# Windowed channel sums by float32r matmuls instead of scans, in a local-norm kernel

## What was changed

From duo 34 on both pairs of U and D are computed on TensorE. ScalarE copies U, multiplied by the inverse variance, into a float32r tile (the high part); VectorE subtracts that from the scaled U and keeps the difference as a second float32r tile (the low part). D is summed from both parts, with an unscaled float32r band as moving, whose column ranges are widened to even bounds. What made the channel sums (GpSimd's two operations, ScalarE's square of the line, VectorE's scans, the scale by group) goes.

```diff
+EVEN_SPAN = [(a - a % 2, b + b % 2) for a, b in SPAN]
+EVEN_AT = [sum(b - a for a, b in EVEN_SPAN[:j]) for j in range(CHUNKS + 1)]
...
+FIRST_IN_PARTS = DUOS + 2
+PART_RING = 2
...
 def square_xc(n):
...
-    own = own_pairs(n) * PCOLS
-    nc.scalar.activation(xc2_of(n)[:, 0:own], xc_of(n)[:, 0:own], ACT.Square).then_inc(xc2_ready, 1)
+    nc.scalar.activation(xc2_of(n), xc_of(n), ACT.Square).then_inc(xc2_ready, 1)
...
 def keep_u(n):
     act.wait_ge(u_ready, n + 1)
     if n >= U_RING:
         act.wait_ge(d_ready, n - U_RING + 1)
...
+    for j in range(CHUNKS):
+        ins = nc.scalar.activation(chunk_of(part(0, n), j), U[:, :, 128 * j:128 * (j + 1)], ACT.Copy,
+                                   scale=inv_var[:, j:j + 1])
+    ins.then_inc(us_ready, 1)
...
+def box20_of_parts(bank, n, pair_ready):
+    for i in range(DUO):
+        for j, (first, end) in enumerate(EVEN_SPAN):
+            at = i * PCOLS + 128 * j
+            for k in range(len(parts)):
+                mm = nc.tensor.matmul(bank[:, i, first:end], part(k, n)[:, at:at + 128],
+                                      plain_b20[:, EVEN_AT[j]:EVEN_AT[j + 1]], start=j == 0 and k == 0,
+                                      stop=j == CHUNKS - 1 and k == len(parts) - 1, skip_group_check=True)
+        if pair_ready and i == 0:
+            mm.then_inc(pair_ready, 1)
+    return mm
...
 def box_u(n):
...
-    box5(U, xc2_of(n), b5d, own_pairs(n), second).then_inc(u_ready, 1)
+    if in_parts(n - 1):
+        pe.wait_ge(low_ready, nth_in_parts(n - 1) + 1)
+    box5(U, xc2_of(n), b5d, DUO, second).then_inc(u_ready, 1)
...
 def sum_d(n):
...
-    mm = box20(d_bank(n), u[:, n % U_RING, :], batch(n), own_pairs(n), tail_d_ready if in_tail(n) else None)
-    if summed(n):
-        k = nth_summed(n)
-        pe.wait_ge(of_20_ready, k + 1)
-        mm = nc.tensor.matmul(d_bank(n)[:, 1, 0:PCOLS], b5d[:, :], of_20[k % SUM_RING], start=True, stop=True)
+    pair_ready = tail_d_ready if in_tail(n) else None
+    if in_parts(n):
+        pe.wait_ge(low_ready, nth_in_parts(n) + 1)
+        if n == FIRST_IN_PARTS:
+            pe.wait_ge(bands_ready, 2)
+        mm = box20_of_parts(d_bank(n), n, pair_ready)
+    else:
+        mm = box20(d_bank(n), u[:, n % U_RING, :], batch(n), DUO, pair_ready)
     mm.then_inc(d_ready, 1)
...
+def keep_low(n):
+    dve.wait_ge(us_ready, n + 1)
+    for j in range(CHUNKS):
+        ins = nc.vector.scalar_tensor_tensor(chunk_of(part(1, n), j), U[:, :, 128 * j:128 * (j + 1)],
+                                             inv_var[:, j:j + 1], chunk_of(part(0, n), j), ALU.mult, ALU.subtract)
+    ins.then_inc(low_ready, 1)
...
 def quotient(n, arrived, behind_t1=None, before_ratio=None):
-    if summed(n + 2):
-        sum_windows(n + 2)
...
     if before_ratio:
         before_ratio()
+    if in_parts(n + BOX_AHEAD) and n + BOX_AHEAD < TOTAL:
+        keep_low(n + BOX_AHEAD)
```

More of the change, by code:

```diff
@@ L6 @@
 F32 = mybir.dt.float32
+F32R = mybir.dt.float32r
 ALU = mybir.AluOpType
@@ L110, in window_ratio_kernel @@
         xc = sb("xc", [128, XC_RINGS[0], DCOLS])
+        parts_at = [nc.sbuf_base - 4 * XC_RINGS[0] * DCOLS]
         u = sb("u", [128, U_RING, DCOLS])
@@ L113, in window_ratio_kernel @@
         ratio = sb("ratio", [128, RATIO_RINGS[0], DCOLS])
+        parts_at.append(nc.sbuf_base - 4 * RATIO_RINGS[0] * DCOLS)
+        parts = [nc.alloc_sbuf_tensor_at(f"parts{i}", [128, PART_RING, DCOLS], F32R, offset=at)
+                 for i, at in enumerate(parts_at)]
         duos_of = lambda slot, slots: xs[:, slot * STEP:(slot + slots) * STEP, :].rearrange("p r c -> p (r c)")\
@@ L119, in window_ratio_kernel @@
         b20 = sb("b20", [128, SPANS])
+        plain_b20 = ctx.enter_context(nc.sbuf_tensor("plain_b20", [128, EVEN_AT[CHUNKS]], F32R))
         b20_r = [sb("b20_r", [128, SPANS]), b20]
         mean_c = sb("mean_c", [128, PAIR, C])
-        averager = [sb(f"averager{b}", [128, 128]) for b in range(BATCH)]
+        averager = [sb("averager", [128, 128])]
         c1_row = u[:, 0, 0:W]
@@ L156, in window_ratio_kernel @@
         offsets_ps = offsets_wide_ps[:, :, 0:COEFS]
[L158 to L169, removed]
+        late_averager = xs[:, SUM_SLOT * STEP, 0:128]
         first_loaded = sem("first_loaded")
@@ L194, in window_ratio_kernel @@
         inv_ready = sem("inv_ready")
[L195 to L202, removed]
+        late_var_folded = sem("late_var_folded")
+        plain_b20_ready = sem("plain_b20_ready")
+        low_ready = sem("low_ready")
         added = [sem(f"added{i}") for i in range(ADD_RING)]
@@ L265, in slot, with in_parts, nth_in_parts, part @@
             return t if t < HALF else RAW + t - HALF
[L267 to L271, removed]
+        def in_parts(n):
+            return FIRST_IN_PARTS <= n
+        def nth_in_parts(n):
+            return n - FIRST_IN_PARTS
+        def part(i, n):
+            return parts[n % PART_RING][:, i, :]
+        def chunk_of(flat, j):
+            return pairs(flat)[:, :, 128 * j:128 * (j + 1)]
         def accumulated(n):
@@ L289, in nth_pair @@
             return (n - TOTAL + TAIL) * DUO + i + 1
-        def own_pairs(n):
-            return 1 if summed(n) else DUO
         def added_of(n):
@@ L449, in _ @@
             pool.wait_ge(pool_own, own[0])
-            nc.gpsimd.memset(averager[1][:, :], 1.0 / (WEIGHTS[1] * 128)).then_inc(bands_ready, 1)
+            nc.gpsimd.memset(plain_b20[:, :].bitcast(F32), 0.0).then_inc(pool_own, 1)
+            pool.wait_ge(pool_own, own[0] + 1)
+            for j, (first, end) in enumerate(SPAN):
+                at = EVEN_AT[j] + first - EVEN_SPAN[j][0]
+                ins = nc.gpsimd.tensor_copy(plain_b20[:, at:at + end - first], b20[:, SPAN_AT[j]:SPAN_AT[j + 1]])
+            ins.then_inc(bands_ready, 1)
             def centre(n):
@@ L493, in finish @@
                   .then_inc(out_ready, 1)
-            def normalise(n):
-                k = nth_summed(n)
[L498 to L523, removed]
             pool.wait_ge(first_loaded, 16)
@@ L534, in _ @@
                     finish(n)
-                    clear_sums()
+                    pool.wait_ge(n_ready, (SUM_SLOT + 1) * STEP_DUOS)
+                    nc.gpsimd.memset(late_averager, 1.0 / (WEIGHTS[1] * 128)).then_inc(bands_ready, 1)
                     for j in range(len(LATE_SETS)):
@@ L540, in _ @@
                     centre(m)
[L541 to L544, removed]
                 if m != DUOS:
                     finish(n)
-                if m == FIRST_SUMMED:
-                    normalise(m)
         @block.scalar
@@ L591, in keep_u @@
                     act.wait_ge(d_ready, n - U_RING + 1)
-                own = own_pairs(n)
-                nc.scalar.activation(pairs(u[:, n % U_RING, :])[:, 0:own, :], in_bank(U)[:, 0:own, :], ACT.Copy)\
-                  .then_inc(us_ready, 1)
+                if not in_parts(n):
+                    nc.scalar.activation(pairs(u[:, n % U_RING, :]), in_bank(U), ACT.Copy).then_inc(us_ready, 1)
+                    return
+                if n == FIRST_IN_PARTS + 1:
+                    act.wait_ge(out_ready, DUOS)
+                for j in range(CHUNKS):
+                    ins = nc.scalar.activation(chunk_of(part(0, n), j), U[:, :, 128 * j:128 * (j + 1)], ACT.Copy,
+                                               scale=inv_var[:, j:j + 1])
+                ins.then_inc(us_ready, 1)
             def square_s(n):
@@ L675, in _ @@
                     square_box(n - 1 + BOX_AHEAD)
-                    act.wait_ge(group_var_ready, 1)
-                    nc.scalar.activation(root_ps, dev_sum[:, :], ACT.Abs_reciprocal_sqrt)
-                    nc.scalar.activation(mean_sum[:, :], dev_sum[:, :], ACT.Abs_reciprocal_sqrt).then_inc(root_ready, 1)
                 if n + BOX_AHEAD < TOTAL:
@@ L684, in _ @@
                     square_xc(n + SQUARE_AHEAD)
-                if summed(n + SQUARE_AHEAD):
-                    square_line(n + SQUARE_AHEAD)
                 if n not in (MEAN_AT, VAR_AT):
@@ L735, in box_s @@
                 if n == VAR_AT + BOX_AHEAD:
-                    pe.wait_ge(group_var_ready, 1)
-                if n == VAR_AT + BOX_AHEAD + 1:
-                    pe.wait_ge(root_refined, 1)
+                    pe.wait_ge(late_var_folded, 1)
                 box5(S, xc_of(n), b5).then_inc(s_ready, 1)
@@ L792, in average_late_means @@
                 pe.wait_ge(mean_sum_ready, 1)
-                return nc.tensor.matmul(mean_ps[1], averager[1][:, :], mean_sum[:, :], start=True, stop=True)
+                pe.wait_ge(bands_ready, 3)
+                return nc.tensor.matmul(mean_ps[1], late_averager, mean_sum[:, :], start=True, stop=True)
             def average_squares(b):
@@ L802, in average_squares @@
                                           start=True, stop=True)
-                if b:
-                    by_group = ssq_c[:, 0, :].rearrange("p (g c) -> p g c", g=GROUPS)
```

(33 more changed lines are left out.)

## The computation

```python
g = (v - mean) / sqrt(var + 1e-5)          # 32 groups of 6 channels, per batch
s = box_sum(g, w, 5)                       # 5 columns
num = box_sum(s * s, c, 20)                # 20 channels
d = box_sum(box_sum(g * g, w, 5), c, 20)
out = x + nan_to_num(num / (d * c1), nan=1)   # c1: columns of the window inside the row
```

## The kernel as it stood

| | |
|---|---|
| time, median of 3 runs | 360.67 us (360.63 to 360.88) |
| profiled execution: own time, span | 360.62 us, 358.4 us |
| PE, PEld busy in the span | 96%, 93% |
| DVE, ACT, POOL busy in the span | 88%, 76%, 72% |
| share of the chain that ended last: PE | 77% |
| 211.60 to 340.00 us (128.40 us): PE, DVE, ACT, POOL busy | 128.40, 121.20, 97.75, 113.47 us |

### Its profile

The page is one execution under the profiler, slowest core; times in us unless marked ns, Lnnn a source line. Parts: engine busy times, 40 slices in busy tenths (PEclk is TensorE's granted clock), DMA queues, the critical chain, the costliest instruction groups (busy, mean ns, idle before and its releaser), DMA issues.

```text
span 358.4 us, 7717 instructions
## 1 busy us (share of the span) xinstructions
PE 344.2 (96%) x2810; PEld 333.8 (93%) x2810; DVE 316.3 (88%) x663; ACT 271.4 (76%) x407; POOL 258.2 (72%) x203
## 2 busy tenths in 40 slices
PE   3999989999999999999999999999999999999993
PEld 3999979999999999999999999999999999999993
DVE  1999985666899999899999899999999999999986
ACT  1555548989899999999965777777777777777772
POOL 5000027697888888888868799899888888888753
PEclk9999999999999999999999999999999999999999
DMA  7999600279899996222221127776657776666684
GB/s 239 327 327 327 191 2 0 91 218 275 277 283 275 286 278 217 98 90 90 88 90 42 49 90 176 177 176 153 158 136 174 178 176 164 157 165 162 159 209 134
DMA packets 68565, 61.84 MB, mean 173 GB/s; under 512 B 1200, under 2 KB 66736, under 8 KB 68528
## 3 DMA queue, kind: packets, MB, share of 16 engines
q1 hardware_dynamic: 66240, 50.14, 45.2%
q0 software_dynamic: 2016, 11.01, 15.5%
q10 hardware_dynamic: 272, 0.20, 0.2%
HBM read 25.17 MB, written 25.17 MB: 140 GB/s over the span
## 4 chain that ended last, share of the span: by engine, by line
PE 77%; ACT 5%; DVE 2%; issue 1%; POOL 1%; POOLq 0%; DVEq 0%; ACTq 0%
PE N L711 24%; PE U L702 17%; PE S L702 13%; PE D L711 13%; PE D L769 5%; PE S L711 5%; ACT xs L612 2%; ACT xc L576 1%; ACT q L630 1%; ACT u L593 1%; POOL xs L480 1%; DVE ratio L876 0%; POOLq L104 0%; ACT b_r L664 0%; DVE xs L1034 0%
## 5 line engine op out<-in xcount | busy, mean ns | idle before, releaser
L702 PE MATMUL S<-b,xs 128*128 128x128 f32 x564 | 72.1, 278 | 5.8 <-DMA xs<-x 5.7
L492 POOL TENSOR_TENSOR xs<-xs,ratio 128x768 f32<-128x768 f32 x32 | 58.4, 1825 | 24.5 <-DVE ratio L1023 24.5
L702 PEld LDWEIGHTS S<-b,xs 128*128 128x128 f32 x564 | 68.2, 194 | 6.0 <-issue 5.7
L1015 DVE SCALAR_TENSOR_TENSOR N<-N,q 128x768 f32<-128x768 f32 x62 | 59.4, 958 | 2.0 <-PE N L711 1.2
L472 POOL TENSOR_TENSOR xs<-xs,mean_c 128x768 f32<-128x768 f32 x31 | 60.7, 1957 | 0.0
L472 POOL TENSOR_TENSOR xc<-xs,mean_c 128x768 f32<-128x768 f32 x31 | 56.7, 1830 | 2.2 <-PE U L702 2.2
L630 ACT ACTIVATE q<-D 128x768 f32<-128x768 f32 x48 | 38.9, 810 | 24.6 <-PE D L769 13.7
L636 ACT ACTIVATE q<-q 128x768 f32<-128x768 f32 x62 | 52.3, 844 | 2.0
L711 PE MATMUL N<-b_r,xs 128*128 128x138 f32 (+2 forms) x384 | 52.4, 285 | 0.3 <-DVE ratio L1023 0.2
L711 PE MATMUL N<-b,xs 128*128 128x138 f32 x372 | 50.0, 283 | 0.0
L711 PEld LDWEIGHTS N<-b_r,xs 128*128 128x128 f32 x384 | 48.4, 190 | 1.1 <-issue 0.9
(11 more groups left out here) (119 smaller groups left out, 645.7 us busy)
## 6 DMA issues: line engine op xcount, KB each, us to landing
out<-xs SPq DMA_DIRECT2D x30, 768.0 KB, 3.9
xs<-x SPq DMA_DIRECT2D x18, 768.0 KB, 5.1
xs<-x SPq DMA_DIRECT2D x7, 1536.0 KB, 15.1
xs<-xs POOLq DMA_DIRECT2D x14, 768.0 KB, 5.8
out<-xs SPq DMA_DIRECT2D x2, 384.0 KB, 3.6
out<-xs SPq DMA_DIRECT2D x3, 192.0 KB, 2.0
out<-xs ACTq DMA_DIRECT2D x1, 192.0 KB, 2.6
```

What stands on the lines that cost most here:

```text
L492: nc.gpsimd.tensor_tensor(x_flat(n), x_flat(n), ratio_of(n), ALU.add)\
L702: mm = nc.tensor.matmul(bank[:, i, chunk], rows[:, at:at + 128], weights[:, :], start=True, stop=True)
L1015: nc.vector.scalar_tensor_tensor(in_bank(N), in_bank(N), TINY, pairs(q[:, n % Q_RING, :]), ALU.add, ALU.mult).then_inc(t2_ready, 1)
```

## Expected

It took the loop over VectorE's subtraction to bound the kernel: a duo goes from 4.83 to about 5.15 us, 9 us over 28 duos, with 1.3 more and about 1.0 back elsewhere; 361 + 9 = 370 us, range 363 to 383.

## On the chip

Slower: a run takes 5.4% more time than it did.

The kernel after takes 380.12 us (median; 379.83 to 380.55 in 4 runs) against 360.69 us before: a ratio of 1.0537, 95% interval 1.0522 to 1.0551, so 19.4 us slower. The profiled execution of after took 380.55 us, its span is 378.7 us.

The account below looks back on a forecast made before the run.

Parts of the forecast that it names:

- TensorE sets the pace of duos 34 to 63, and relieving VectorE is worth nothing: Duos 34 to 63: TensorE's issue fills 4.83 us; removing VectorE's two scans gains nothing unless TensorE gets less to do.
- U for both pairs costs 0.66 us more a duo: TensorE, U taken for both pairs again: 0.66 us more per duo.
- The two duos between: Duos 32 and 33, with the old full D and now a full U: 1.3 us more.
- A float32r matmul costs half to a whole float32 record: D's 12 float32r matmuls on TensorE: 0.73 us at half a record each, 1.45 at a whole one.
- The bounds, 0.73 to 1.45 us for D: D per duo on TensorE; with 4.13 us for U, N and S, TensorE's sum is 4.86 to 5.58.
- this loop of U, N, t2 and subtraction: Next duo's U waits for VectorE's subtraction behind t2, which waits for N: 5.15 us a duo, S and D hidden beside.
- The mis-sized term: VectorE's subtraction of the high part: three third-size operations, about 0.33 us apart and 0.42 alone, 1.07 us together.
- The forecast's five terms: The loop per duo: U 1.34, N 1.61, t2 0.9, subtraction 1.07, semaphores and weight load some 0.25 us; stated as 5.15.
- The last two duos give back 1.0 us: The last two duos have no U and give back about 1.0 us.
- A whole record for each float32r matmul makes it 382 us: D on TensorE, side case: each float32r matmul costs a whole record, and the kernel takes 382 us.
- Float32r below half a record brings 4.80 us a duo or less, and 359.5 us: Rival: also the subtraction ends before S and D; 4.80 us a duo or less, about 359.5 us; faster 0.06.
- the forecast's own terms: Whole kernel: from 361 us, the change over 28 duos, 1.3 more for duos 32 and 33, about 1.0 back at the end.

## Review

### Why the prediction was wrong in size

The direction was right: slower, because TensorE sets the pace and gets more to do. The size was half of what came: 9 us were forecast and 19.4 measured. The main cause of the 19.4 us is TensorE's work per duo (4 rows): 5.46 us instead of 4.82, over 28 duos 18.0 us. U (the 5-column sums of the square) of the second pair adds 0.68, and the new D (the 20-channel sums of U) gives only 0.04 back for it, because each of its 12 float32r matmuls holds TensorE for 0.112 us, the pace of a 128-column weight load. N and S, the sums for the numerator, stay as they were.

- *TensorE sets the pace of duos 34 to 63, and relieving VectorE is worth nothing.* Right. VectorE lost 19 us of work and GpSimd 59, and the chain over the duos of after is TensorE alone, D 1.30, U 1.38, N 1.45, S 1.34.
- *U for both pairs costs 0.66 us more a duo.* Right: 0.68. The two duos between, with the old D and the full U, were given 1.3 and took 1.26.
- *A float32r matmul costs half to a whole float32 record (a float32 matmul shows as two records in the trace), and the likeliest case was taken at half, or at least low enough, with D under 1.0 us, to hide.* This is the step that failed. The bounds, 0.73 to 1.45 us for D, held; the choice within them, for which the forecast had no row, did not. D took 1.34, 0.112 a record. The choice looked at columns and not at weights. With 64 moving columns instead of 138 the kernel stayed at 379.75 us and the record at 0.112; with 256 columns the record was 0.119; with 64 stationary columns instead of 128 it fell to 0.072. So the weight load decides. Rows of the trace before said as much, on the line that averages the squares, where the moving operand has a single column:

```profile
193.95 0.75 PEld L801 LDWEIGHTS S<-averager,ssq_c 128*128 128x128 f32 x6
194.06 0.73 PE L801 MATMUL S<-averager,ssq_c 128*128 128x1 f32 x6
...
194.62 0.30 PEld L805 LDWEIGHTS S<-ssq_c,averager 128*128 128x128 f32 x2
```

  From the first weight load of these six float32 records to the next group's it is 194.62 - 193.95 = 0.67 us, 0.112 a record, the same with one moving column as with 128. If a float32r load keeps that pace, twelve of them bound D at 1.34 or more; with these rows the forecast would have been 4.13 (U, N and S) + 1.34 to 1.45 = 5.47 to 5.58 us a duo. The Trainium skill, page "TensorE: Matmul & The Clock Gate", section "LDWEIGHTS (loading the stationary operand)", puts a weight load at its columns divided by 1.2, in ns, an estimate of 107 ns for 128 columns. The 0.112 us from load to load here agree within 5%; the record of one load lasts 0.192 us, as successive loads overlap. For 64 columns the same formula gives an estimate of 53 ns; in the run with 64 stationary columns the loads came 0.072 us apart, more than that.
- *U of the next duo waits for VectorE's subtraction, which stands behind t2, its operation on N; this loop of U, N, t2 and subtraction closes at 5.15 us and sets the duo.* The mechanism is there, the size was off and it does not bind. With the low matmuls left out and the subtraction kept, the loop showed at 5.34 us and the kernel took 377.04 us. The mis-sized term is the subtraction: 1.07 us was worked out from half-size operations without a scalar per partition; it took 1.26. (The forecast's five terms add to 5.17, not 5.15.) In the kernel after the loop lies 0.12 us under TensorE's 5.46, so the wait of U for the subtraction costs nothing there; it would cap what a cheaper D could win at about 3 us.
- *The last two duos give back 1.0 us.* They did not: from D of duo 62 to the end it is 0.5 us more than before. D, whose saving was to give it, took 1.34 against 1.38. N of duo 62 then waits 0.54 us for the ratio of duo 61, which comes late on VectorE because the subtraction stands ahead of it.
- *A whole record for each float32r matmul makes it 382 us.* That side branch is what came about, at 380.1, since D took 1.34 and not 1.45.
- *Float32r below half a record brings 4.80 us a duo or less, and 359.5 us.* It did not come: the record took 0.112, not under 0.06. By the forecast's own terms 4.80 a duo gives 361 - 0.8 + 1.3 - 1.0 = 360.5 us.

Without the low part (its matmuls, its subtraction and its waits left out) a duo took 4.80 us, with no gap on TensorE, and the kernel 360.63 us, ratio to before 0.9994 (0.9983 to 1.0005): the copies of ScalarE and the new order do not hold TensorE up by themselves. Without the split at all, D from float32, it took 382.83 us: the split is a little better than the plain way, and both lose to the half-size D and U that the scans had made possible. The first 0.56 us of the spans' difference, ahead of duo 32, is not explained; the two spans are single executions, and the medians differ by 19.4 where the spans differ by 20.3.

### What to carry to other kernels

Before a matmul is split into cheaper types, count the weight loads. With a 128x128 stationary each record here cost 0.11 to 0.12 us, float32r with 64 to 256 moving columns and float32 with 1 to 147 alike, so two float32r parts, one record each, cost about what one float32 matmul did with its two. Look in the trace for a matmul with almost no moving columns; the distance from its weight load to the next is the floor. And where one engine fills its time without gaps, work taken from another engine has to be paid for by less work on the full one, or it is only moved.

### What the runs showed of the hardware that was not expected

- A float32r matmul leaves one record where a float32 matmul leaves two. At 256 moving columns it still took 0.119 us, under 0.47 ns a column; the float32 matmul of 384 columns in the kernel before took 0.65 us, 1.7 ns a column. The lower cost per column shows here only with the wide moving operand; with 64 to 148 columns the record stayed at 0.112 us.
- Three 256-value operations on VectorE with a scalar per partition, writing float32r, took 1.26 us together, 0.475 on average for one, where a 384-value one near the end of the kernel before took about 0.55: a third less data, 14% less time.
